# Scores and the rows' part of the output as one split fp32r product with a matmul mask

## The diff under test

The keys' 120 columns and the 256 columns of the rows' weights stand side by side in one moving operand `mov` of 376 columns, in an fp32r high part and an fp32r low part. The turned rows `hT` are split in the same way; they are no longer double buffered. ScalarE writes the high parts, VectorE the low parts. TensorE makes scores and rows' part by twelve products in place of eight f32 ones, into a bank that both share, double buffered. The mask is built once, one batch to a partition, in bf16, and a selecting product adds it to the scores. VectorE takes the maximum of the scores, and ScalarE's exponential reads them from PSUM with a scale and a shift. The turned rows of the old and the new x share the bank psXT, and the order of work on each engine moves. The lengths are loaded to 16 partitions, on ScalarE's queue.

```diff
-            kn = sb("kn", [P, DC, L])
-            tS = sb("tS", [P, QT, L])
+            mov = sb("mov", [P, 2, DC, L + D], F32R)
...
-            psSE = bank("psSE", [P, 4, P], one)
-            psO = bank("psO", [P, QT, 512], one)
-            psX2T = bank("psX2T", [P, QT, DC, P], one)
+            psSE = bank("psSE", [P, 512], one)
             psR = bank("psR", [P, 512], one)
-            psP = bank("psP", [P, 512], one)
+            psSO = bank("psSO", [P, 2, QT, 512], one)
...
-            sp.dma_start(leni[:, :], len_d.rearrange("(a n) -> a n", a=1).to_broadcast([P, NB])).then_inc(s_pos, 16)
+            act.dma_start(at16[:, :], cond_d.rearrange("(n a) -> n a", a=1)).then_inc(s_pos, 16)
+            act.dma_start(leni[:, :], len_d.rearrange("(n a) -> n a", a=1)).then_inc(s_pos, 16)
+            act.dma_start(wc[:, DC:2 * DC, :], wc_d[:, DC:2 * DC, :]).then_inc(s_wc, 16)
+            act.dma_start(wc[:, 0:DC, :], wc_d[:, 0:DC, :]).then_inc(s_wcn, 16)
...
 # ScalarE
+                    act.wait_ge(s_wcc, 1)
+                    act.activation(mov[:, 0, :, L:L + D], wc[:, DC:2 * DC, :], ACT.Copy).then_inc(s_wch, 1)
-                    act.activation(kn[:, :, :], psK, ACT.Copy, scale=-1.0).then_inc(s_kn, 1)
+                    act.wait_ge(s_s, 2 * n)
+                    act.activation(mov[:, 0, :, 0:L], psK, ACT.Copy).then_inc(s_kn, 1)
+            def exponents(b, j):
+                act.wait_ge(s_t, QT * b + 1 + j)
+                act.wait_ge(s_en, room(b, 1))
+                e = act.activation(ex[:, j, :], psSO[:, b % 2, j, 0:L], ACT.Exp, bias=shift[:, j:j + 1],
+                                   scale=rstd[:, (b - 1) % RR, j:j + 1], accum_out=rsum[:, j:j + 1])
...
-                act.activation(hT[:, n % 2, :, :, :], psXT[:, :, :, :], ACT.Copy).then_inc(s_hT, 1)
+                act.wait_ge(s_s, QT * n)
+                act.activation(hT[:, 0, :, :, :], psXT[:, :, :, :], ACT.Copy).then_inc(s_hT, 1)
...
 # VectorE
-                dve.tensor_tensor(low_side[:, :, :], place_in,
-                                  first[:, part_of].unsqueeze(2).to_broadcast([P, MB, L]), ALU.is_lt)
...
+                dve.tensor_scalar(outside[:, :], far16[:, :], -OUTSIDE, None, ALU.mult).then_inc(s_out, 1)
...
-                        t = dve.tensor_tensor_reduce(out=tS[:, j, :], in0=psSE[:, j, 0:L], in1=bias[:, a, :],
-                                                     scale=rstd[:, (a - 1) % RR, j:j + 1], scalar=BIG,
-                                                     op0=ALU.add, op1=ALU.min, accum_out=tmin[:, j:j + 1])
+            def highest(b, j):
+                dve.wait_ge(s_s, QT * b + 1 + j)
+                dve.tensor_reduce(smax[:, j:j + 1], psSO[:, b % 2, j, 0:L], AX.X, ALU.max).then_inc(s_top, 1)
...
+            def shifts(b, j):
+                dve.scalar_tensor_tensor(out=shift[:, j:j + 1], in0=smax[:, j:j + 1], scalar=-1.0,
+                                         in1=rstd[:, (b - 1) % RR, j:j + 1], op0=ALU.mult,
+                                         op1=ALU.mult).then_inc(s_t, 1)
+            def rest_of_keys(b):
+                dve.tensor_tensor(mov[:, 1, :, 0:L], psK, mov[:, 0, :, 0:L].bitcast(F32),
+                                  ALU.subtract).then_inc(s_knl, 1)
+            def rest_of_rows(b):
+                dve.tensor_tensor(hT[:, 1, :, :, :], psXT[:, :, :, :], hT[:, 0, :, :, :].bitcast(F32),
+                                  ALU.subtract).then_inc(s_hTl, 1)
...
 # VectorE, order in a step: (take_scores, best_score) add_residual(o), highest(a, 0), shifts(a, 0),
 # statistics(n), highest(a, 1), shifts(a, 1), new_statistics(o), ... new_moments(o), rest_of_keys(n),
 # ... en(a), new_variance(o), (router work), rest_of_rows(n), low(e), (router work)
...
 # TensorE, a step
                 if here(a):
-                        for c in range(DC):
-                            mm = pe.matmul(psSE[:, j, 0:L], hT[:, a % 2, j, c, :], kn[:, c, :],
-                                           start=c == 0, stop=c == DC - 1)
+                    pe.wait_ge(s_knl, after(a))
+                    pe.wait_ge(s_hTl, after(a))
+                    pe.wait_ge(s_wcl, 1)
+                    pe.wait_ge(s_out, 1)
+                    pe.wait_ge(s_th, room(a, 2))
+                    for j in range(QT):
+                        i = 0
+                        for hpart, mpart in ((0, 0), (0, 1), (1, 0)):
+                            for c in range(DC):
+                                mm = pe.matmul(psSO[:, a % 2, j, 0:L + D], hT[:, hpart, j, c, :], mov[:, mpart, c, :],
+                                               start=i == 0, stop=False)
+                                i += 1
+                        pe.matmul(psSO[:, a % 2, j, 0:L], pick[:, a:a + 1].to_broadcast([NB, P]), outside[:, :],
+                                  start=False, stop=True).then_inc(s_s, 1)
+                if g is not None:
+                    number(g)
+                if a == NB - 1:
+                    turn_x(0)
+                if here(o):
+                    new_rows(o)
...
-                            pe.matmul(psO[:, j, 0:D], hT[:, a % 2, j, c, :], wc[:, DC + c, :], start=c == 0, stop=False)
...
 # then keys(n), router(o), turn_rows(n), transposes of en(a), values(n), context part of the output(a)
             def turn_rows(n):
-                pe.wait_ge(s_hT, room(n, 1))
+                pe.wait_ge(s_h2T, max(0, n - 1))
...
             def new_rows(b):
-                        mm = pe.transpose(psX2T[:, j, c, :], xt[:, b % XR, j, c * P:(c + 1) * P], ident[:, :])
+                        mm = pe.transpose(psXT[:, j, c, :], xt[:, b % XR, j, c * P:(c + 1) * P], ident[:, :])
```

More of the change, by code:

```diff
@@ L194, in build @@
             cond = sb("cond", [P, NB])
[L195 to L198, removed]
+            at16 = sb("at16", [NB, 1])
+            leni = sb("leni", [NB, 1], I32)
+            lenf = sb("lenf", [NB, 1])
+            first = sb("first", [NB, 1])
+            last = sb("last", [NB, 1])
+            low16 = sb("low16", [NB, L])
+            far16 = sb("far16", [NB, L])
+            outside = sb("outside", [NB, L], BF16)
+            pick = sb("pick", [NB, NB], BF16)
             gw = sb("gw", [P, DC, NE])
@@ L226, in build @@
             wsum = sb("wsum", [P, DC])
-            tmin = sb("tmin", [P, QT])
+            smax = sb("smax", [P, QT])
+            shift = sb("shift", [P, QT])
             rsum = sb("rsum", [P, QT])
@@ L335, in build @@
         s_kn = sem("s_kn")
+        s_knl = sem("s_knl")
         s_hT = sem("s_hT")
+        s_hTl = sem("s_hTl")
+        s_wch = sem("s_wch")
+        s_wcl = sem("s_wcl")
         s_vg = sem("s_vg")
         s_s = sem("s_s")
+        s_top = sem("s_top")
+        s_out = sem("s_out")
         s_t = sem("s_t")
@@ L623, in step @@
                 if here(o):
[L624 to L630, removed]
+                    residual(o)
+                if here(a):
+                    exponents(a, 0)
                 if s == NB - 1:
                     round_x(0)
+                if here(o):
+                    new_rows(o)
                 if here(a):
[L634 to L639, removed]
+                    exponents(a, 1)
+                if n == 0:
+                    keep_rows(n)
+                    act.wait_ge(s_wcc, 1)
+                    act.activation(mov[:, 0, :, L:L + D], wc[:, DC:2 * DC, :], ACT.Copy).then_inc(s_wch, 1)
                 if here(n):
-                    if n == 0:
-                        keep_rows(n)
                     act.wait_ge(s_k, after(n))
-                    act.wait_ge(s_s, room(n, 1))
-                    act.activation(kn[:, :, :], psK, ACT.Copy, scale=-1.0).then_inc(s_kn, 1)
-                    if n >= 1:
-                        keep_rows(n)
+                    act.wait_ge(s_s, 2 * n)
+                    act.activation(mov[:, 0, :, 0:L], psK, ACT.Copy).then_inc(s_kn, 1)
+                if n >= 1 and here(n):
+                    keep_rows(n)
                 if s == -1:
@@ L658, in step @@
                     stage_high(0, 1)
+                if here(a):
+                    act.wait_ge(s_eTp, after(a))
+                    act.wait_ge(s_o, room(a, 1))
+                    act.activation(eT[:, :, :], psSE[0:L, 0:QT * P].rearrange("p (j q) -> p j q", q=P),
+                                   ACT.Copy).then_inc(s_eT, 1)
+                if here(n):
+                    act.wait_ge(s_v, after(n))
+                    act.activation(vg[:, n % 2, :], psV[0:L, :], ACT.Copy, scale=gauss[:, n:n + 1]).then_inc(s_vg, 1)
                 if s in SPLIT_AT:
@@ L1106, in step @@
                     take_scores(r)
[L1107 to L1111, removed]
-                        t = dve.tensor_tensor_reduce(out=tS[:, j, :], in0=psSE[:, j, 0:L], in1=bias[:, a, :],
-                                                     scale=rstd[:, (a - 1) % RR, j:j + 1], scalar=BIG,
```

(113 more changed lines are left out.)

101 lines of the change are left out of this document (43 added, 58 removed).

## The computation

```
x: [16, 256, 256] f32, ctx: [16, 120, 256] f32, p_t: [16] f32, len: [16] i32
h = layernorm(x)                                   # eps 1e-5
score = einsum('nqh,hk,nlk->nql', h, W_a, ctx)
mask  = (idx < max(p_t - 16, 0)) | (idx > min(p_t + 16, len))
align = softmax(where(mask, -1e9, score)) * exp(-(idx - p_t)**2 / 128)
x = x + tanh(concat([align @ ctx, h], -1) @ W_c.T)
h = layernorm(x)
top2 = top_k(h @ gate_w.T, 2); probs = softmax(top2 scores)       # 8 experts
x = x + sum over the two experts of probs * ((silu(h1) * h2) @ w3.T),  h1, h2 = split(h @ w12.T)
```

## Where the time went without the edit

| quantity | value |
|---|---|
| median of 3 runs | 473.3 us |
| profiled execution, its own time | 473.19 us |
| its span | 471.4 us |
| TensorE busy | 452.3 us (96%) |
| VectorE busy | 347.3 us (74%) |
| ScalarE busy | 281.2 us (60%) |
| GpSimd busy | 203.5 us (43%) |
| granted TensorE clock, mean | 0.997 |
| chain that ended last | TensorE 86%, VectorE 7%, ScalarE 2% |

### One profiled run, no edit

How to read it: one execution, slowest core, us unless ns; L and a number is a source line. 1 busy time by engine, 2 the same in 40 slices (tenths; PEclk the granted TensorE clock), 3 DMA queues, 4 the chain that set the end, 5 groups by cost and what they waited for, 6 DMA issues and landing times.

```text
span 471.4 us, 11085 instructions
## 1 busy us (share of the span) xinstructions
PE 452.3 (96%) x3500; PEld 432.6 (92%) x3500; DVE 347.3 (74%) x925; ACT 281.2 (60%) x527; POOL 203.5 (43%) x179
## 2 busy tenths in 40 slices
PE   5899999999999999999999999999999999999993
PEld 5798999999899998999999999999999999987772
DVE  5898787788898788767776776776777667677770
ACT  2556555556666565656656656665665666566751
POOL 3113676677757476343244234224323233424222
PEclk9999999999999999999999999999999999999998
DMA  7786789976343495434325324423522442332222
GB/s 242 246 278 166 265 260 329 306 243 206 111 125 107 60 302 102 66 52 89 48 46 83 58 48 64 76 47 51 89 50 47 80 60 35 50 55 47 35 28 31
DMA packets 39689, 55.22 MB, mean 117 GB/s; under 512 B 4432, under 2 KB 35280, under 8 KB 38608
## 3 DMA queue, kind: packets, MB, share of 16 engines
q1 hardware_dynamic: 25776, 35.49, 24.6%
q0 software_dynamic: 13296, 18.23, 22.5%
q10 hardware_dynamic: 560, 0.79, 0.5%
HBM read 29.44 MB, written 25.05 MB: 116 GB/s over the span
## 4 chain that ended last, share of the span: by engine, by line
PE 86%; DVE 7%; ACT 2%; issue 2%; DMA 1%; POOLq 0%; SPq 0%; ACTq 0%; DVEq 0%
PE psHa L1609 19%; PE psHb L1609 19%; PE psY L1632 19%; PE psO L1505 5%; PE psO L1529 3%; PE psX L1592 3%; PE psSE L1472 2%; PE psR L1557 2%; PE psKV L1484 2%; PE psY L1672 2%; PE psKV L1511 2%; PE psHa L1646 2%; PE psHb L1646 2%; DMA leni<-length 1%; PE psX2T L1547 1%
## 5 line engine op out<-in xcount | busy, mean ns | idle before, releaser
L582 POOL DMA_INDIRECT out_rows<-yb,meta x71 | 115.5, 1626 | 191.1 <-ACT yb L736 153.5
L1072 DVE TENSOR_TENSOR stage<-w,stage 128x1024 fp32r<-128x1024 f32 x78 | 95.6, 1225 | 36.7 <-ACT stage L708 36.2
L1609 PE MATMUL psHb<-xt,stage 128*128 128x256 f32 x768 | 99.7, 286 | 0.4 <-ACT th L689 0.4
L1632 PE MATMUL psY<-w,ht 128*128 x768 | 97.9, 283 | 0.8 <-DVE ht L1082 0.8
L1609 PE MATMUL psHa<-xt,stage 128*128 128x256 f32 x768 | 97.7, 283 | 1.0 <-DVE xt L1062 1.0
L1632 PEld LDWEIGHTS psY<-w,ht 128*128 128x128 f32 x768 | 94.6, 192 | 1.2 <-issue 1.0
L1609 PEld LDWEIGHTS psHa<-xt,stage 128*128 128x128 f32 x768 | 94.4, 192 | 1.3 <-DVE xt L1062 1.2
L1609 PEld LDWEIGHTS psHb<-xt,stage 128*128 128x128 f32 x768 | 93.9, 191 | 0.5 <-issue 0.5
L708 ACT ACTIVATE stage<-w 128x1024 fp32r x78 | 82.6, 1059 | 11.1 <-issue 3.5
L555 POOL DMA_INDIRECT expert_rows<-x,idx x64 | 64.5, 1008 | 37.1 <-DVE idx L958 21.4
L1078 DVE TENSOR_TENSOR sil<-sil,psHb 128x512 f32<-128x512 f32 x32 | 22.0, 687 | 44.7 <-ACT sil L723 44.5
(11 more groups left out here) (191 smaller groups left out, 605.3 us busy)
## 6 DMA issues: line engine op xcount, KB each, us to landing
xb<-expert_rows SPq DMA_DIRECT2D x32, 272.0 KB, 3.6
w<-w_experts SPq DMA_DIRECT2D x8, 1024.0 KB, 7.4
w<-w_experts SPq DMA_DIRECT2D x8, 512.0 KB, 5.2
out_rows<-x SPq DMA_DIRECT2D x16, 256.0 KB, 2.6
x<-x_in SPq DMA_DIRECT2D x15, 256.0 KB, 3.5
expert_rows<-tail SPq DMA_DIRECT2D x9, 272.0 KB
cx<-context SPq DMA_DIRECT2D x16, 120.0 KB, 4.5
out_rows<-yb,meta POOLq DMA_INDIRECT x71, 4.1
```

The costliest lines, as they stand in the source:

```text
L582: pool.indirect_dma_start(out_d, bass.IndirectOffsetOnAxis(ap=meta[:, k % MR, h, NE:NE + 1].bitcast(I32), axis=0), yb[:, k % 2, h, :], Non ...
L1072: dve.tensor_tensor(stage[h][:, 1, :, :], w12[:, ds(e, 1), :, h * PAIR:(h + 1) * PAIR].rearrange("p a b c -> p (a b) c"), stage[h][:, 0, : ...
L1609: mm = pe.matmul(psH[h][:, m, side, :], stage[h][:, wpart, 2 * c + side, m * P:(m + 1) * P], xt2[:, j % 2, xpart, c, :], start=n == 0, sto ...
L1632: mm = pe.matmul(psY[:, h, :], ht[:, hpart, c, h * P:(h + 1) * P], w3_flat[:, ds(w + (wpart * W3 + c * D), D)], start=c == 0 and h == 0 an ...
```

## Timing with the edit

The edit cost 5.0% of the run time.

The changed kernel takes 497.5 us (median of 4 runs, 494.85 to 499.05), against 473.6 us for the kernel before in the same measurement: 1.0496 times as long, 95% interval 1.045 to 1.0542. It was forecast at 465 us.

The account below looks back on a forecast made before the run. The prediction took TensorE to bound the changed stage and summed 473.3 us before, - 7.5 for TensorE's saving, + 2.5 for VectorE's stalls and - 3 at the start to about 465 us, with a range from 457 to 472 us.

Parts of the forecast that it names:

- TensorE bounds the stage, and what it saves is on the path: First stage, sixteen steps of about 7 us: TensorE is always busy, so its saving shortens the kernel if VectorE keeps up.
- TensorE saves 0.4 to 0.6 us a step: Scores and rows' part: 2.62 us removed, 2.1 us of products and about 0.1 us of mask added; 6 to 9 us over sixteen steps.
- at most 0.175 us by columns: Time of one product of 376 columns, scaled from 0.119 us for mostly 256 columns in the expert stage.
- 0.1 us was taken for the two mask products: TensorE's added time per step for the mask, beside 2.1 us for the twelve products.
- VectorE gains 0.9 us a step and takes 2 to 3 us of the gain away: First stage: remainders of rows and keys bring VectorE to nearly a full step, so some steps that also route stall.
- The start gains 3 us: Kernel start and first four steps: shorter wait for lengths and a mask built once, less two added splits, save 3 us.
- The wait of 6.05 us for the lengths: Kernel start: the chain's wait for the broadcast lengths, expected to help once they go to 16 partitions.
- The mask builds that were counted as a gain in the first steps: First four steps: a mask build of about 2.2 us each, replaced by one build; part of the 3 us.
- The expert stage stays as it is: Expert stage, after the changed stage: no change in its time.
- The strongest way to the other side is a ring through VectorE and the shared bank, 0.3 us a step, 476 us: First stage: VectorE's added 0.9 us and the shared bank make a ring longer than the step; slower overall given 0.11.

## Looking back

### Why the prediction was wrong

**The main cause.** The changed kernel took 497.5 us in place of 473.6. The largest of three losses, 11.7 of 25.2 us between the two traces, is in the steps of the first stage, which went from 7.45 to 8.35 us: the change closed a loop through three engines whose length is longer than TensorE's work. In this ring come the context part on TensorE, tanh on ScalarE, residual addition, maxima and statistics on VectorE, exponential and copy of the new rows on ScalarE, router's product and turned rows on TensorE, then the weights and the next context part. About half of the loss is the order on ScalarE: with its rounding of w3 moved away from ahead of the tanh, and nothing else changed, steps were 7.93 us and the kernel took 490.2 us. Moving the second exponential and the keys' remainder besides gave no more (7.92 us, 491.8 us). The other half went when the new rows got a PSUM bank of their own and the next rows were turned ahead of the router's product: 7.42 us and 483.6 us. In that run the steps' whole loss is back. Bank and order of the turned rows were changed together there; that the order needs the bank is read from the kernel, where new rows and next rows each fill the whole of the shared bank, so that the next rows can't be written before the new ones have been copied out.

**"TensorE bounds the stage, and what it saves is on the path."** True of the kernel before, where the chain of a step from 60 to 100 us is TensorE alone (busy 39.94 of 40 us), and false after the change (36.88). This is the step that failed: the saving was counted on the path of the kernel before, though the order around it was changed, and a loop over ScalarE and VectorE became the path. Shortening the products by 0.5 us a step, by leaving the mask out, moved the steps by less than 0.1 us while the ring was closed.

**"TensorE saves 0.4 to 0.6 us a step."** It saved 0.07 us. The forecast took 2.62 us away and put 2.1 us of products and 0.1 us of mask in their place. The twelve products of 376 columns took 2.06 us, 0.172 us each, and the estimate of at most 0.175 us by columns was good. The mask was mis-sized: 0.1 us was taken for the two mask products, and they cost 0.5 us (2.55 us with them in the chain, 2.06 us without). So even with no ring the change as written could give about 1 us over sixteen steps, and not 6 to 9. With the mask product made over 128 partitions in place of 16 it was 2.26 us.

**"VectorE gains 0.9 us a step and takes 2 to 3 us of the gain away."** The amount was right: 5.97 to 6.96 us a step. The step, however, was 7.45 us before and not the 7 us that the forecast took, so VectorE was less full than it said, and the consequence was mis-sized: a stall of 2 to 3 us was allowed for, and the steps lost 11.7. VectorE kept a sixth of its time idle, and with both remainders left out (1.1 us of work) the steps fell by 0.4 us alone, to a kernel of 489.5 us. What counted more was where its work stood.

**"The start gains 3 us."** It lost 6.6 us. Before, the first scores needed only keys and turned rows and started at 9.90 us, while VectorE still built the mask; the rows' part followed at 13.05 us. The fused product needs everything at once: means of w_c, centring, rounding, remainder, both remainders of rows and keys, and it started at 15.86 us. The timeline has this chain:

```profile
8.94 2.08 PE L1518 MATMUL psSO<-wc,part 128*128 128x256 f32 x4 [3.41 <-DMA wc<-w_c]
...
11.05 0.69 DVE L1247 TENSOR_TENSOR wc<-wc,psSO 128x512 f32<-128x512 f32 x1 [4.00 <-PE psSO L1518]
...
11.77 0.63 ACT L645 ACTIVATE mov<-wc 128x512 fp32r<-128x512 f32 x1 [5.62 <-DVE wc L1247]
...
13.25 0.67 DVE L1251 TENSOR_TENSOR mov<-wc,mov 128x512 fp32r<-128x512 f32 x1
...
15.86 2.28 PE L1503 MATMUL psSO<-mov,hT 128*128 128x376 f32 x6
```

The wait of 6.05 us for the lengths did go from the chain, and one of 6.14 us for w_c stands in its place. With that load issued earlier the kernel took 497.3 us, no measured gain. Two groups also ran slowly: in the chain the first values' products took 2.03 us and the first half of the fused product 1.72 us, where they took 0.86 to 0.88 and 1.03 us in the steps that followed, about 1.8 us together, although the granted clock reads 1.00 there. In the trace of the kernel with ScalarE's rounding moved, which has the same start, they were not slow (1.09 and 1.38 us in its timeline, against 2.03 and 2.28), and batch 0 was at its weights 1.3 us sooner. That the long chain is the cause of the rest is read from this timeline and was not isolated by a run. The mask builds that were counted as a gain in the first steps lay beside TensorE's work before: the three steps with one took 7.46 us each on average, the ten behind them 7.45 us.

**"The expert stage stays as it is."** It did, to 0.1 us. But the passage into it lost 6.9 us, which no term of the sum held. In the changed kernel about 3.3 us of them go with a halved clock (below). Where the clock stayed full, in the trace of the kernel with the rounding moved, the passage lost 3.0 us, with two waits of TensorE in it: 0.53 us for the residual addition and 1.33 us ahead of the router's product behind it. No run isolates this. In the kernel of 483.6 us, with the new rows in a bank of their own, 6.0 us of loss at the passage and 6.0 us at the start remain.

**"The strongest way to the other side is a ring through VectorE and the shared bank, 0.3 us a step, 476 us."** The mechanism was near the right one and its size was not: the step grew by 0.9 us, the ring was given a chance of about one in ten, and half of its loss came from ScalarE's order, which the forecast did not name. (0.3 us in sixteen steps on top of the 3 us gain at the start gives 475 us, not 476.) It had not been walked from row to row. The trace of the kernel before had the rows for it: tanh 0.84 us, addition 0.68, two statistics 0.8, exponential 0.6, copy 0.6, router 0.8, turned rows 0.44, context part 0.97, and the gaps between engines.

### What to carry to other kernels

A product that joins two others waits for the operands of both: here it started at 15.86 us, where the scores had started at 9.90 us and the rows' part at 13.05 us. Before counting a saving of the busiest engine, walk the loop from one batch's buffer to the next through the new order and the shared banks, with each engine's durations and gaps, and compare the loop with the present step. When an experiment takes one wait away and the step stays, look in the chain for where the wait went: here it went from the softmax weights to the router's product, and from 7.92 us on only a bank of their own for the new rows, with the next rows ahead of the router, shortened the step by more than 0.1 us.

### What the runs showed of the hardware

A small product over few partitions isn't small. Behind fp32r products over 128 partitions, each mask product over 16 partitions had its weight load start 0.24 us late with nothing to wait for that the profile shows, and took 0.15 us of the chain; over 128 partitions the late start is gone and it takes 0.07 us. A load over 16 partitions:

```profile
80.19 0.09 PEld L1506 LDWEIGHTS psSO<-outside,pick 16*128 16x128 bf16 x1 [0.24 <-issue]
```

The Trainium skill, in "TensorEngine Tiling (Array Packing)", section "Key Properties", says that changing the tiling mode drains TensorE. The late start and its absence fit that, if a product over 16 partitions runs in another mode than one over 128; no run here shows the mode.

The Trainium skill, in "PSUM — Partial Sum Buffer", section "PSUM bank collisions raise a hardware error", says that two engines may not use one bank and quadrant at the same time, so access is ordered by bank. No run here shows a collision. Where the router's scores moved into the bank of the weights' transposes, the kernel has further waits that keep two engines from using that bank at once, and took 483.6 us with them.

TensorE's clock fell by half at the passage in nine of the ten traces of the changed kernel and its variants. Busy time by stretch of the changed kernel, with the granted clock in the third column from the end:

```profile
140.00:142.00 2.00, 1.33 (x4) 1.13 (x5) 1.79 (x5) 0.81 (x2) 1.67 (x3) 0.68 0.23 74
142.00:144.00 2.00, 2.00 (x6) 1.62 (x5) 0.89 (x5) 0.47 (x1) 1.90 (x2) 0.50 0.22 70
...
152.00:154.00 2.00, 2.00 (x11) 2.00 (x10) 1.59 (x5) 0.22 (x1) 1.70 (x2) 0.50 0.19 70
```

TensorE had paused before each fall, 0.88 us at 139.8 us and 1.32 us at 148.1 us, and then ran at 0.50 of its speed, 1.2 GHz. In the slow stretches the values took 1.71 us in place of 0.86, the context part 1.45 in place of 0.87, the weights' transposes 0.68 in place of 0.43 and the first expert product 4.47 in place of 2.88: about 3.3 us. The profiled execution of the kernel with ScalarE's rounding moved had pauses of 0.58, 0.53 and 1.33 us there, kept a clock of 1.00, and its passage took 23.0 us in place of 26.9. So a pause of that length doesn't always bring the fall. Of four executions of that one kernel, two took 487.3 and 488.0 us at a mean granted clock of 0.998 and two 492.4 and 492.5 us at 0.982.
